# Windowed attention: another order of squares, exponentials, reciprocal, rotation and sums on three engines

**Profile.** How to read it: one execution, slowest core, us unless ns; L and a number is a source line. 1 busy time by engine, 2 the same in 40 slices (tenths; PEclk the granted TensorE clock), 3 DMA queues, 4 the chain that set the end, 5 groups by cost and what they waited for, 6 DMA issues and landing times. The chain is left out here.

```text
span 626.3 us, 13190 instructions
## 1 busy us (share of the span) xinstructions
PE 566.2 (90%) x4160; PEld 374.8 (60%) x4160; DVE 424.2 (68%) x856; ACT 461.7 (74%) x1733; POOL 369.3 (59%) x361
## 2 busy tenths in 40 slices
PE   8979999788899899899899899899898699898985
PEld 3454665556676676676676676676676546464544
DVE  7837745466666666676676776776766567979595
ACT  3737544798898898898888888888888446665644
POOL 3311100578898898898898898898898410011132
PEclk9999999999999999999999999999999899999989
DMA  9996632013244233233233233233233230020203
GB/s 294 219 188 88 68 38 30 9 36 76 52 60 76 50 59 76 50 59 75 50 62 72 50 66 68 50 70 65 50 65 70 51 109 2 2 35 0 35 2 67
DMA packets 96206, 41.39 MB, mean 66 GB/s; under 512 B 83888, under 2 KB 91056, under 8 KB 96048
## 3 DMA queue, kind: packets, MB, share of 16 engines
q1 hardware_dynamic: 91664, 31.05, 23.4%
q0 software_dynamic: 4512, 9.96, 11.2%
HBM read 22.91 MB, written 3.67 MB: 42 GB/s over the span
## 5 line engine op out<-in xcount | busy, mean ns | idle before, releaser
L687 PE MATMUL outb<-wo,cT 128*128 128x256 f16 x768 | 95.5, 275 | 11.0 <-DVE cT L909 10.9
L1026 POOL TENSOR_TENSOR m<-m,l1xn 128x512 f32<-128x512 f32 x64 | 81.4, 1272 | 33.0 <-DVE l1xn L898 33.0
L687 PEld LDWEIGHTS outb<-wo,cT 128*128 128x128 f16 x768 | 74.0, 98 | 33.7 <-DVE cT L909 18.9
L672 PE MATMUL proj<-wq,xnT 128*128 128x512 f16 x384 | 93.4, 379 | 0.7 <-PEq L286 0.6
L817 ACT ACTIVATE sq<-proj 128x128 bf16<-128x128 f32 x256 | 67.4, 278 | 32.9 <-PE proj L672 31.9
L1040 POOL TENSOR_TENSOR hdnT<-pr,hdnT 128x512 f16<-128x512 f32 x64 | 74.2, 1160 | 18.5 <-ACT hdnT L825 17.7
L1050 POOL TENSOR_TENSOR pr<-pr,rden 128x512 f32<-128x512 f32 x64 | 66.8, 1043 | 2.0 <-DVE rden L939 2.0
L1032 POOL TENSOR_TENSOR m<-m,ss 128x512 f32<-128x512 f32 x64 | 66.8, 1043 | 0.4
L894 DVE TENSOR_TENSOR m<-proj,rope 128x512 f32<-128x512 f32 x64 | 43.8, 685 | 24.3 <-ACT sq L817 24.3
L672 PEld LDWEIGHTS proj<-wq,xnT 128*128 (+1 forms) x384 | 37.4, 98 | 32.5 <-issue 0.8
L909 DVE TENSOR_TENSOR cT<-ctxb,cT 128x512 f16<-128x512 f32 x64 | 43.7, 683 | 14.4 <-ACT cT L805 14.4
(11 more groups left out here) (180 smaller groups left out, 1286.7 us busy)
## 6 DMA issues: line engine op xcount, KB each, us to landing
vwin<-vown SPq DMA_DIRECT2D x32, 128.0 KB, 2.6
x_sb<-in_x SPq DMA_DIRECT2D x4, 512.0 KB, 7.4
wq<-in_wq POOLq DMA_DIRECT2D x4, 512.0 KB, 9.5
wo<-in_wo POOLq DMA_DIRECT2D x4, 512.0 KB, 11.1
wf<-in_wf POOLq DMA_DIRECT2D x4, 512.0 KB, 9.8
kT<-kT SPq DMA_DIRECT2D x14, 128.0 KB, 2.8
x<-x_sb SPq DMA_DIRECT2D x3, 512.0 KB, 5.3
x<-y POOLq DMA_DIRECT2D x6, 256.0 KB, 4.7
```

The source lines that it names most:

```text
L672: mm = e.matmul(bk[:, :], k.xnT[:, xs, kd, tokens(u)], w[:, ws, kd, cols], start=(kd == 0 and i == 0), stop=(kd == KD - 1 and i == 2))
L687: mm = e.matmul(out_b[u.b][:, 0:D], cT[:, cs, h].rearrange("p w q -> p (w q)"), k.wo[:, ws, u.g * G + h, :], start=(u.g == 0 and h == 0 an ...
L1026: nc.gpsimd.tensor_tensor(first, first, second, ALU.add).then_inc(chain, 1)
```

**Starting point.**

| what | value |
|---|---|
| time, median of 3 runs | 625.45 us (623.42 to 628.88) |
| the profiled execution: its time, its span | 628.12 us, 626.3 us |
| granted clock, mean | 0.992 |
| busy in the span: PE, DVE, ACT, POOL | 566.2, 424.2, 461.7, 369.3 us |
| busy from 230 to 310 us (inside attention): PE, DVE, ACT, POOL | 73.97, 55.65, 70.33, 69.60 us of 80 |

**Reference program.**

```python
x = L0_attn_x                                   # 2 x 1024 x 256, float32
xn = _layernorm(x)
q, k, v = xn @ Wq.T, xn @ Wk.T, xn @ Wv.T       # 16 query heads, 4 key/value heads of 128
q, k = _rms_norm(q, qn_w), _rms_norm(k, kn_w)
q, k = q * cos + _rotate_half(q) * sin, k * cos + _rotate_half(k) * sin
q = q * 128 ** -0.5
scores = where((0 <= i - j) & (i - j <= 64), q @ k.T, lowest)
ctx = softmax(scores) @ v
s = ctx @ Wo.T
x = x + s * silu(ffn0(xn))
... # a second layer: linear attention and another FFN, not touched
```

**Modification.** On ScalarE the order in a step becomes: high half of the context, high half of the probabilities, query halves, key halves, exponentials, and then the squares of the projected queries. On VectorE the reciprocal of the softmax sums comes ahead of the rotation. On GpSimd the normalisation of the probabilities comes ahead of the sum of the rotated halves, and that sum is followed at once by its scaling.

```diff
--- before.py
+++ after.py
@@ -803,19 +803,6 @@
 
                         s.wait_ge(ctx_done, u.n + 1)
                         nc.scalar.activation(cT[:, HI], ctx_view, ACT.Copy).then_inc(c_hi, 1)
-                    u = unit(j, l, TURN, part)
-                    if u:
-
-                        s.wait_ge(q_turn, u.n + 1)
-                        nc.scalar.activation(qT[:, HI], turn_view, ACT.Copy).then_inc(q_hi, 1)
-                    u = unit(j, l, PROJ, part)
-                    if u:
-
-                        s.wait_ge(q_proj, u.n + 1)
-                        bk = proj_b[1 if u.g == 2 else 0]
-                        for h in range(G):
-                            r = nc.scalar.activation(sq[:, u.par, h], bk[:, h * DH:(h + 1) * DH], ACT.Square, accum_out=ss[:, u.g, h:h + 1])
-                        r.then_inc(q_sq, 1)
                     u = unit(j, l, SPLIT, part)
                     if u:
 
@@ -823,6 +810,11 @@
                         if not (isinstance(u.n, int) and u.n < 2):
                             s.wait_ge(p_turn[u.par], turned(u) - 16)
                         nc.scalar.activation(prow[:, u.par, HI], pr[:, u.par], ACT.Copy).then_inc(p_hi, 1)
+                    u = unit(j, l, TURN, part)
+                    if u:
+
+                        s.wait_ge(q_turn, u.n + 1)
+                        nc.scalar.activation(qT[:, HI], turn_view, ACT.Copy).then_inc(q_hi, 1)
                     t = own(j, l, KEYS, part)
                     if t:
 
@@ -839,6 +831,14 @@
                             ex = nc.scalar.activation(pr[:, u.par, i, :], score_banks[u.par][:, i * P:(i + 1) * P], ACT.Exp,
                                                       bias=nmax[:, u.g, i:i + 1], accum_out=den[:, u.g, i:i + 1])
                         ex.then_inc(exped, 1)
+                    u = unit(j, l, PROJ, part)
+                    if u:
+
+                        s.wait_ge(q_proj, u.n + 1)
+                        bk = proj_b[1 if u.g == 2 else 0]
+                        for h in range(G):
+                            r = nc.scalar.activation(sq[:, u.par, h], bk[:, h * DH:(h + 1) * DH], ACT.Square, accum_out=ss[:, u.g, h:h + 1])
+                        r.then_inc(q_sq, 1)
                     u = unit(j, l, PROJ, part)
                     if u:
 
@@ -924,6 +924,11 @@
                         v.wait_ge(k_hi, t.tile + 1)
                         nc.vector.tensor_tensor(own_keys(t, LO), score_banks[(l - SPLIT) % 2][:, :].rearrange("p (h c) -> p h c", h=HKV),
                                                 own_keys(t, HI), ALU.subtract).then_inc(k_lo, 1)
+                    u = unit(j, l, SCORE, part)
+                    if u:
+
+                        v.wait_ge(exped, u.n + 1)
+                        nc.vector.reciprocal(rden[:, u.g, :], den[:, u.g, :]).then_inc(recip, 1)
                     u = unit(j, l, PROJ, part)
                     if u:
 
@@ -932,11 +937,6 @@
 
                             v.wait_ge(q_chain, u.n - 1)
                         rotate(m1[:, u.g], m2[:, u.par], proj_b[1 if u.g == 2 else 0], 0, u.j).then_inc(q_rot, 1)
-                    u = unit(j, l, SCORE, part)
-                    if u:
-
-                        v.wait_ge(exped, u.n + 1)
-                        nc.vector.reciprocal(rden[:, u.g, :], den[:, u.g, :]).then_inc(recip, 1)
                     t = own(j, l, 0, part)
                     if t:
 
@@ -1021,12 +1021,9 @@
                     nc.gpsimd.memset(kT[:, b, 0, :, :, 0:BLK], 0.0).then_inc(zeroed, 1)
                     nc.gpsimd.memset(vown[:, b, 1], 0.0).then_inc(x_added, 1)
 
-                def add(first, second, chain):
+                def normalise(first, second, sums, chain, scaled, n, done):
 
                     nc.gpsimd.tensor_tensor(first, first, second, ALU.add).then_inc(chain, 1)
-
-                def scale(first, sums, chain, scaled, n, done):
-
                     p.wait_ge(scaled, n + 1)
                     p.wait_ge(chain, n + 1)
                     nc.gpsimd.tensor_tensor(first.rearrange("p (h d) -> p h d", d=DH), first.rearrange("p (h d) -> p h d", d=DH),
@@ -1038,11 +1035,6 @@
 
                         p.wait_ge(p_hi, u.n + 1)
                         nc.gpsimd.tensor_tensor(prow[:, u.par, LO], pr[:, u.par], prow[:, u.par, HI], ALU.subtract).then_inc(p_lo, 1)
-                    u = unit(j, l, PROJ, part)
-                    if u:
-
-                        p.wait_ge(q_rot, u.n + 1)
-                        add(m1[:, u.g], m2[:, u.par], q_chain)
                     u = unit(j, l, SCORE, part)
                     if u:
 
@@ -1051,13 +1043,14 @@
                                                 ALU.mult).then_inc(normed, 1)
                     u = unit(j, l, PROJ, part)
                     if u:
-                        scale(m1[:, u.g], ss[:, u.g], q_chain, q_scale, u.n, q_ready)
+
+                        p.wait_ge(q_rot, u.n + 1)
+                        normalise(m1[:, u.g], m2[:, u.par], ss[:, u.g], q_chain, q_scale, u.n, q_ready)
                     t = own(j, l, 0, part)
                     if t:
 
                         p.wait_ge(k_rot, t.tile + 1)
-                        add(km1[:, :], km2[:, :], k_chain)
-                        scale(km1[:, :], kss[:, :], k_chain, k_scale, t.tile, k_ready)
+                        normalise(km1[:, :], km2[:, :], kss[:, :], k_chain, k_scale, t.tile, k_ready)
                     u = unit(j, l, GATE, part)
                     if u and u.g == HKV - 1:
```

**Outcome.** The edit cost 2.1% of the run time.

| | time, us | ratio to the kernel before, 95% interval |
|---|---|---|
| before | 625.77 (623.42 to 628.88, 4 runs) | |
| changed | 639.42 (636.97 to 641.29, 4 runs) | 1.0213 [1.0156, 1.027] |

What follows compares the result with a forecast made beforehand. The prediction took TensorE to bound attention. From 625 us it took off 18 (16 us for the low-half wait, an estimated 2 us for smaller gaps before the output product), giving 607; it predicted 608 us, between 596 and 626.

Steps and rivals of the forecast that it cites:

- The wait of the scores for the low half of the keys vanishes, about 1 us in each of 16 key steps.: In attention's key-turning units, TensorE's scores would no longer wait for VectorE's low half of the keys: 16 x 1 us = 16 us.
- The exponentials fill ScalarE's idle time, off the path.: On ScalarE in attention, exponentials would fill its wait for the projection, off the path; no separate size given.
- GpSimd's new order costs nothing, as each query has a unit of slack before it is turned.: On GpSimd in attention, normalising probabilities ahead of a later sum should cost nothing, each query having a whole unit of slack.
- It ends slower if the late rotation holds the projection bank, 32 times 1 us.: In two of four attention units, squares 1.37 us later delay the rotation freeing the projection bank: 641 us; slower, chance 0.14.
- the slack of 1 us: Before the next projection needing the rotation's bank: about 1 us of slack, since four other products stand between.
- TensorE sets the pace at 94% busy.: Inside attention, TensorE sets the pace, busy about 94% of the stage, leaving little more to win than its remaining gaps.

**Why the prediction was wrong.**

The main cause: with the squares of the projected queries behind the exponentials on ScalarE, VectorE's rotation comes late, and a late rotation holds the bank that TensorE's next projection needs. In the step in which a tile's first queries and its keys are projected, TensorE now waits 0.74 us for it, 10.4 us over 14 tiles, and the step, from the start of one unit's scores to that of the next, took 6.81 us where it had taken 5.88 (medians). The gain that was to pay for this, in the step in which keys are turned, did not come: 6.24 us instead of 6.33. A tile of four units took 24.04 us where it had taken 23.40, and the whole kernel 639.42 us (ratio 1.0213).

The rotation is late because ScalarE and VectorE feed each other in a closed loop. Squares release the rotation; the context's low half and the maximum of the next scores stand behind the rotation in VectorE's queue; the maximum releases the exponentials, and the next squares stand behind those. With the loop left closed and one 0.6 us operation taken out of it, by letting VectorE take the maximum ahead of the context's low half, the wait for the bank vanished and the kernel took 620.4 us (0.9849). The same swap in the old kernel, which lacks the loop, made it slower (636.73 us, 1.0142). With the squares alone moved back ahead of the exponentials and the key read still early, the kernel took 631.72 us (1.0064). The squares' new place alone, in the old kernel, closes a longer loop through GpSimd and took 699.21 us (1.1142).

That the gain stayed away has a cause of its own: ScalarE's probability half, now ahead of the query half and the key read, waits for GpSimd's normalisation. With GpSimd's sums and scaling of the rotated keys cut to one head of four, ScalarE read the keys 0.76 us after their turn began, where the changed kernel takes 1.62 and the old one 1.73; the step took 5.38 us, and the kernel 625.33 us (0.9965), although the wait for the bank stayed. With the squares put back ahead of the exponentials and of the key read too, the loop and the wait for the bank were gone, and the kernel was as slow, 641.09 us (1.0201), with 36.8 us of waits for GpSimd and 7.27 us for the step with the turned keys. So the loop is not the only cost. The earlier probability half, the earlier reciprocal and GpSimd's new order cost as much without it; no run takes these three apart, and that it is the probability half is argued from its waits for GpSimd, 1.1 us in the old kernel. The shares depend on what else is moved and do not add up.

Step by step:

- *The wait of the scores for the low half of the keys vanishes, about 1 us in each of 16 key steps.* This term of the sum failed. The wait vanished, 12.5 us becoming none, but the time did not: the scores began 3.61 us after the turn of the keys began, against 3.71 (medians). ScalarE was to read the keys about 0.7 us after that (305.9 - 305.20) and read them after 1.62. The context product ahead of the scores now waits for transposed probabilities instead, 8.6 us, and TensorE's waits in all were 12.5 + 9.4 + 1.2 + 0.7 = 23.8 us before and 24.0 us after. By the steps the 16 us were 16 x 0.09 = 1.4 us, an estimate. The idea was sound: with GpSimd's key sums cut, so that the probability half was not held up, the step was 0.95 us shorter than in the old kernel, and with the squares ahead of the exponentials the early key read made the difference between 1.0201 and 1.0064.
- *The exponentials fill ScalarE's idle time, off the path.* This is the step that failed and that cost the time. The filled time was the slack that let VectorE rotate one unit while ScalarE made the exponentials of another. Afterwards ScalarE waited 30.7 us for the maximum and VectorE 50.2 us for the squares, in turn, and TensorE 10.4 us for the rotation.
- *GpSimd's new order costs nothing, as each query has a unit of slack before it is turned.* The queries had that slack, as TensorE nowhere waited to turn them. But it was counted for the queries alone, while the late rotation also holds the operations queued behind it on GpSimd, and the probability half waits for the normalisation among them: 14.5 us, once a tile. No run moved GpSimd's order by itself, so its own price stays open.
- *It ends slower if the late rotation holds the projection bank, 32 times 1 us.* This rival, given the lesser chance, is what came, and the slack of 1 us set against it was not there. But it came in one of the two units, the other having the key projection between. The time named for it, 641 us, is close to the measured one partly by chance: it sets 32 us of loss against 16 of gain, where the steps show 16 x 0.93 = 15 us, an estimate, against 1.4. It also counts the rotation late by the exponentials' length alone, and not by their wait for the maximum.
- *TensorE sets the pace at 94% busy.* The 73.97 of 80 us in the table of the page before are 92.5%; over four such windows, 150 to 470 us, it was 299.36 of 320 us before, 93.6%, and 296.10 us after. Its matmul instructions fell from 2482 to 2403 in that time, by 3.2%, and its busy time by only 1.1%. The Trainium skill, "Perfetto Trace Analysis", section "Identifying the Most-Contended Engine", calls the busy share of matmuls a poor measure of how close a kernel is to its limit, as they are pipelined, and names the weight loads' share as one of two better ones. Here the trace agrees, with 214.68 us of weight loads falling to 205.78, by 4.1%. VectorE, ScalarE and GpSimd lost busy time as well.

Behind attention lie 3.4 of the 13.2 us between the two profiled spans. They go with the granted clock there: 125.0 us after, with three stretches of 15 us at 0.89, against 121.6 us before, with one. Among the profiles of the six experiments the one with three such stretches took 124.9 us, those with one 121.5 and 121.6 us, and those with none 119.9 to 120.0 us, whatever the order in attention. Whether the change has a part in the clock is open.

**What to carry to other kernels.**

Before an operation is moved into another engine's idle time, follow what it releases, through every in-order queue behind that, until the path comes back to the operation: if it comes back, the sum of the durations around that ring is a lower bound for the step, however idle each engine looks. Two long waits in opposite directions, A for B and B for A in nearly every unit, point at such a ring. They do not price it: with GpSimd's key sums cut, both waits stayed (32.1 and 50.0 us) in a kernel as fast as the old one. The price shows where the engine that sets the pace stands still, so compare its steps, kind by kind, and not the lists of waits: here a wait of 12.5 us vanished and the step became 0.09 us shorter. The cheapest cure may be to move one short operation out of the ring, in a third place.

**What the runs showed of the hardware.**

VectorE took its work in program order: the scores were complete at 314.05, and the maximum began at 316.26, with the rotation, the gating of the output and the context's low half ahead of it. The Trainium skill, "Perfetto Trace Analysis", section "Tensor Engine Instruction (MATMUL, LD_WEIGHTS)", says so of ScalarE, VectorE and GpSimd, and this trace agrees. Unexpected was the size of what order alone does: against the order before, the changed order took 1.0213 of the time, the changed order with one swap 0.9849, and the old order with only the squares moved 1.1142.
